# Self-attention's program loads and splits its weights and sums its bias itself

## The diff under test

The two programs ahead of `self_phase` are gone. `self_phase` loads the weights, tables, one-hot array (in two halves) and constants on its own queue among the first two token loads. High parts are now made on ScalarE, low parts on VectorE, among the steps of the first unit (`opening(U, 0)`); the arrays as loaded stand in buffers that the first unit does not use yet. The bias is made by the same products and reductions, in the PSUM banks `t` and `o`, on TensorE ahead of the first unit's `VP0` and on VectorE ahead of its `X00`, with `QE6` moved ahead of it.

```diff
-def self_phase(nc, tag, x_in, x_out, ident, w, bias):
+def self_phase(nc, tag, x_in, x_out, ident, w, bias, w_in, plain, onehot_in, tables_in):
...
+        high = [w["qkv"][0][:, :, 1024 * n:1024 * n + 1024] for n in range(3)] + [w["o"][0][:, :, :]]
+
+        full = [probs[:, 2 * n:2 * n + 2, :, :].rearrange("p (c g) h k -> p c (g h k)", c=DC) for n in range(2)]
+        full += [vv[1][:, :, :], kT[1][:, :, :]]
+        low = [w["qkv"][1][:, :, 1024 * n:1024 * n + 1024] for n in range(3)] + [w["o"][1][:, :, :]]
+
+        def opening(U, r):
+            return U.i is None and U.r == r
...
             @block.sync
...
+                def load(n):
+                    sp.dma_start(full[n], w_in[n].rearrange("(c p) n -> p c n", p=P)).then_inc(s_w[n], 16)
...
                     if name == "LDX":
                         wait(sp, s_ln, U.nth(ago=2))
                         sp.dma_start(xs[u][:, :, :], token_rows(x_in, U.first(2), 2)).then_inc(s_x[u], 16)
+                        if opening(U, 0):
+                            sp.dma_start(ident, plain[0]).then_inc(s_id, 16)
+                            load(0)
+                            load(1)
+                        elif opening(U, 1):
+                            load(2)
+                            for t, src in enumerate(tables_in):
+                                sp.dma_start(table[ROWS * t:ROWS * t + ROWS, :], src).then_inc(s_tab, 16)
+                            for i in range(2):
+                                sp.dma_start(onehot[:, 64 * i:64 * i + 64, :], onehot_in[:, 64 * i:64 * i + 64, :]).then_inc(s_oh[i], 16)
+                            load(3)
+                            sp.dma_start(*plain[1]).then_inc(s_plain, 16)
...
             @block.tensor
...
+                def make_bias():
+                    pe.wait_ge(s_split, 5)
+                    for n in range(P // KB):
+                        if KB * n % 64 == 0:
+                            pe.wait_ge(s_oh[KB * n // 64], 16)
+
+                        wait(pe, s_bias, n - 1)
+                        for k in range(KB):
+                            mm = nc.tensor.matmul(bias_ps[n % 2][:, W3 * k:W3 * k + W3], onehot[:, KB * n + k, :],
+                                                  table_parts[:, :, :].rearrange("p n h -> p (n h)"), start=True, stop=True)
+                        mm.then_inc(s_bp, 1)
...
+                    if opening(U, 0):
+                        if name == "LNT":
+                            pe.wait_ge(s_id, 16)
+                        elif name in ("QP0", "QP4", "VP1", "WO0"):
+                            pe.wait_ge(s_wl[("QP0", "QP4", "VP1", "WO0").index(name)], 1)
+                        elif name == "VP0":
+                            make_bias()
...
             @block.scalar
...
+                def make_high(n):
+                    act.wait_ge(s_w[n], 16)
+                    nc.scalar.activation(high[n].bitcast(F32R), full[n], ACT.Copy).then_inc(s_wh[n], 1)
...
+                    if opening(U, 0) and name == "XH":
+                        make_high(0)
...
                         nc.scalar.activation(flat(xnT[0]).bitcast(F32R), m_ps[bank_of("LNT", U)][:, :], ACT.Copy).then_inc(s_xh, 1)
+                        if opening(U, 0):
+                            for n in range(1, 4):
+                                make_high(n)
...
             @block.vector
...
+                def make_low(n):
+                    dve.wait_ge(s_wh[n], 1)
+                    nc.vector.tensor_tensor(low[n].bitcast(F32R), full[n], high[n], ALU.subtract).then_inc(s_wl[n], 1)
+
+                def make_bias():
+                    dve.wait_ge(s_tab, 16 * len(tables_in))
+                    left = table
...
+                    for n in range(P // KB):
+                        dve.wait_ge(s_bp, n + 1)
+                        nc.vector.tensor_reduce(bias[:, :, KB * n:KB * n + KB].rearrange("p h k -> p k h"),
+                                                bias_ps[n % 2][:, 0:KB * W3].rearrange("p (k n h) -> p k h n", k=KB, n=3),
+                                                AX.X, ALU.add).then_inc(s_bias, 1)
+                    hold(s_bias, P // KB)
...
+                    if opening(U, 0) and name == "X00":
+                        copy_qk(6, U)
+                        make_bias()
...
                         nc.vector.tensor_tensor(flat(xnT[1]).bitcast(F32R), m_ps[bank_of("LNT", U)][:, :], flat(xnT[0]), ALU.subtract).then_inc(s_xl, 1)
+                        if opening(U, 0):
+                            make_low(0)
+                            make_low(1)
                     elif k == "Q" and name[1] == "E":
...
+                        if opening(U, 0) and name == "QE6":
+                            return
+                        copy_qk(int(name[2]), U)
+                        if opening(U, 0) and name in ("QE1", "QE5"):
+                            make_low(2 if name == "QE1" else 3)
...
-def bias_phase(nc, onehot_in, tables_in, bias):
...
-            load_split(nc, "attn0_weights", parts, [(ident[:, :], a["eye"]), (qmask[:, :], a["head_rows"])])
-            bias_phase(nc, a["bucket_onehot"], [a["L0_attn_rel_bias"], a["L0_attn_h_bias"], a["L0_attn_v_bias"]], bias)
-            self_phase(nc, "attn0", a["x"], x1, ident[:, :], {"qkv": qkv, "o": wo}, bias)
+            self_phase(nc, "attn0", a["x"], x1, ident[:, :], {"qkv": qkv, "o": wo}, bias,
+                       [a[name] for name in ("L0_attn_Wq", "L0_attn_Wk", "L0_attn_Wv", "L0_attn_Wo")],
+                       [a["eye"], (qmask[:, :], a["head_rows"])], a["bucket_onehot"],
+                       [a["L0_attn_rel_bias"], a["L0_attn_h_bias"], a["L0_attn_v_bias"]])
```

More of the change, by code:

```diff
@@ L707 @@
     "QE7 C11-1 ST1-2 QP6 OH0-1 N02-1 X00 T02-1 QE6 OL0-1 N12-1 LDR0-1 VP3 X10 S1")
-def self_phase(nc, tag, x_in, x_out, ident, w, bias):
+def self_phase(nc, tag, x_in, x_out, ident, w, bias, w_in, plain, onehot_in, tables_in):
+    KB = 8
+    ROWS = 32
+    NT = ROWS * len(tables_in)
+    W3 = 3 * HEADS
     HD = 64
@@ L768, in self_phase @@
         vv = [sb(f"v{u}", [P, 2, HEADS * HD]) for u in range(2)]
-        prob = [sb(f"prob{g}", [P, GH, P]) for g in range(4)]
+        probs = sb("prob", [P, 4, GH, P])
+        prob = [probs[:, g, :, :] for g in range(4)]
         nmax = [sb(f"nmax{g}", [P, GH]) for g in range(4)]
@@ L774, in self_phase @@
         oT = [sb(f"oT_{part}", [P, OC, P]) for part in ("high", "low")]
+        onehot = sb("onehot", [NT, P, P], BF16)
+        table = sb("table", [NT, HEADS])
+        rest = [sb(f"rest{i}", [NT, HEADS]) for i in range(2)]
+        table_parts = sb("table_parts", [NT, 3, HEADS], BF16)
         s_ps = [[pb(f"s{g}{j}") for j in range(2)] for g in range(2)]
@@ L779, in self_phase @@
         o_ps = pb("o")
+        bias_ps = [t_ps, o_ps]
         s_x = [sem(f"x_loaded{u}") for u in range(2)]
@@ L793, in self_phase @@
         s_var, s_rstd, s_ln = sem("variances_made"), sem("rstd_made"), sem("norms_made")
+        s_id, s_plain, s_tab = sem("identity_loaded"), sem("constants_loaded"), sem("bias_tables_loaded")
+        s_oh = [sem(f"onehot{i}_loaded") for i in range(2)]
+        s_w = [sem(f"weights{n}_loaded") for n in range(4)]
+        s_wh, s_wl = [sem(f"weight_highs{n}_made") for n in range(4)], [sem(f"weight_lows{n}_made") for n in range(4)]
+        s_split, s_bp, s_bias = sem("table_parts_made"), sem("bias_products_made"), sem("bias_summed")
         s_pow, s_stat, s_fence = sem("power_set"), sem("statistics_chain"), sem("fence")
@@ L816, in _ @@
                 run_plan(sp, emit, plan, UNITS)
+                sp.wait_ge(s_plain, 16)
                 for b in range(2):
@@ L967, in hold, with copy_qk @@
                     dve.sem_inc(s_fence, 1)
+                def make_low(n):
[4 more added lines that the diff above has]
+                    left = table
+                    for n in range(3):
+                        nc.vector.tensor_copy(table_parts[:, n, :], left[:, :]).then_inc(s_split, 1)
+                        dve.wait_ge(s_split, 2 * n + 1)
+                        if n < 2:
+                            nc.vector.tensor_tensor(rest[n][:, :], left[:, :], table_parts[:, n, :], ALU.subtract).then_inc(s_split, 1)
+                            dve.wait_ge(s_split, 2 * n + 2)
+                            left = rest[n]
+                    for n in range(P // KB):
[4 more added lines that the diff above has]
+                    hold(s_bias, P // KB)
+                def copy_qk(c0, U):
+                    u = U.u
+                    wait(dve, s_qp[c0], U.nth())
+                    t, ch = divmod(2 * c0, 8)
+                    dst = (qT, kT)[t][u]
+                    nc.vector.tensor_copy(dst[:, ch:ch + 2, :].rearrange("p c t -> p (c t)"), m_ps[bank_of(f"QP{c0}", U)][:, :]).then_inc(s_qe[c0], 1)
                 def emit(name, U):
                     u, k = U.u, name[0]
+                    if opening(U, 0) and name == "X00":
+                        copy_qk(6, U)
```

(4 more changed lines are left out.)

## What the kernel has to compute

```python
def _L0_attn_ref(hidden_states, Wq, Wk, Wv, Wo, rel_bias, h_bias, v_bias):
    ...
    q = (hidden_states @ Wq).reshape(b, s, H, DK)
    k = (hidden_states @ Wk).reshape(b, s, H, DK)
    v = (hidden_states @ Wv).reshape(b, s, H, DK)
    scores = jnp.einsum('bqhd,bkhd->bhqk', q, k)
    b1d, bh, bv = _bucket_indices(s)
    bias = rel_bias[b1d] + h_bias[bh] + v_bias[bv]
    scores = scores + jnp.transpose(bias, (2, 0, 1))[None]
    attn = jax.nn.softmax(scores.astype(jnp.float32), axis=-1).astype(scores.dtype)
    out = jnp.einsum('bhqk,bkhd->bqhd', attn, v).reshape(b, s, H * DK)
    return out @ Wo
...
x = x + _L0_attn_ref(_layernorm(x, axis=-1), L0_attn_Wq, L0_attn_Wk, L0_attn_Wv, L0_attn_Wo, L0_attn_rel_bias, L0_attn_h_bias, L0_attn_v_bias)
```

## Where the time went without the edit

| what | value |
|---|---|
| median of 3 runs | 4631.11 us |
| the profiled execution's own time | 4630.25 us |
| its span in the trace | 4628.6 us |
| TensorE matmul busy | 4229.8 us (91%) |
| VectorE busy | 3209.3 us (69%) |
| ScalarE busy | 2180.6 us (47%) |
| 0 to 58.5 us: TensorE busy | 7.59 us |
| 58.5 to 67 us: TensorE busy | 1.11 us |
| 67 to 100 us: TensorE, VectorE, ScalarE busy | 31.58, 17.52, 13.23 us |
| 100 to 135 us: TensorE, VectorE, ScalarE busy | 35.00, 17.61, 20.96 us |

### One profiled run, no edit

One profiled execution on the slowest core, in us unless ns is written; L12 is line 12 of the kernel. 1 busy time (PEld: TensorE's weight loads), 2 busy tenths in 40 slices (PEclk: granted clock), 3 DMA queues, 4 the chain that ended last, 5 costly groups with the idle time before them and its releaser, 6 DMA issues. The chain is left out here.

```text
span 4628.6 us, 113465 instructions
## 1 busy us (share of the span) xinstructions
PE 4229.8 (91%) x39303; PEld 3745.2 (81%) x39304; DVE 3209.3 (69%) x11566; ACT 2180.6 (47%) x5451; POOL 1528.8 (33%) x1545
## 2 busy tenths in 40 slices
PE   4999999999799999657999787999899999999998
PEld 4999999999688888546888676888778888888887
DVE  4555555555488888666776786999867767767776
ACT  2665666566467666301222344888643332333232
POOL 2222222222255555304564455888730000000000
PEclk9999999999999999757999898999999999999999
DMA  2000000000122222103333211222220000000000
GB/s 76 22 24 24 20 20 24 24 20 19 46 68 71 70 67 74 32 0 92 79 80 50 68 65 59 82 78 81 73 64 10 19 10 19 10 19 10 10 15 10
DMA packets 190319, 197.78 MB, mean 43 GB/s; under 512 B 18304, under 2 KB 180496, under 8 KB 189968
## 3 DMA queue, kind: packets, MB, share of 16 engines
q1 hardware_dynamic: 172912, 160.84, 11.4%
q0 software_dynamic: 17152, 33.57, 3.2%
HBM read 135.62 MB, written 58.72 MB: 42 GB/s over the span
## 5 line engine op out<-in xcount | busy, mean ns | idle before, releaser
L423 POOL TENSOR_TENSOR xattn_prob<-xattn_prob,xattn_nmax 128x512 f32<-128x512 f32 x512 | 533.4, 1053 | 335.7 <-DVE xattn_nmax L625 332.2
L625 DVE CUSTOM_DVE_ANT_0 xattn_prob<-xattn_s,xattn_maskadd 128x128 f32<-128x128 f32 x2048 | 454.8, 283 | 46.8 <-PE xattn_s L486 39.3
L586 ACT ACTIVATE xattn_probT<-xattn_t 128x512 f32<-128x512 f32 x512 | 305.7, 597 | 242.6 <-PE xattn_t L506 239.1
L2191 ACT ACTIVATE moe_hT<-moe_h 128x512 fp32r<-128x512 f32 x272 | 171.9, 632 | 504.8 <-DVE moe_h L2278 504.8
L936 ACT ACTIVATE attn_prob<-attn_prob,attn_nmax 128x128 f32<-128x128 f32 x1024 | 397.1, 397 | 17.8 <-DVE attn_nmax L976 17.8
L2293 DVE SCALAR_TENSOR_TENSOR moe_acc<-moe_d,moe_comb,moe_acc 128x256 f32<-128x256 f32 x960 | 397.0, 476 | 0.0
L834 POOL TENSOR_TENSOR attn_prob<-attn_prob,attn_rinv 128x512 f32<-128x512 f32 x256 | 259.8, 1041 | 401.7 <-DVE attn_rinv L982 401.7
L2151 PE MATMUL moe_d<-moe_wdown_high,moe_hT 128*128 128x256 f32 x1088 | 314.1, 289 | 36.3 <-DVE moe_acc L2293 35.1
L506 PE MATMUL xattn_t<-ident,xattn_prob 128*128 128x128 f32 x2048 | 328.1, 283 | 5.0 <-ACT xattn_probT L586 4.6
L572 ACT ACTIVATE xattn_prob<-xattn_prob 128x512 f32<-128x512 f32 x512 | 321.9, 629 | 8.7 <-POOL xattn_prob L423 8.7
L2280 DVE TENSOR_TENSOR moe_hT_lo<-moe_h,moe_hT 128x512 fp32r<-128x512 f32 x272 | 188.5, 693 | 189.8 <-ACT moe_hT L2191 189.8
(11 more groups left out here) (349 smaller groups left out, 13393.4 us busy)
## 6 DMA issues: line engine op xcount, KB each, us to landing
xattn_cs<-ctx SPq DMA_DIRECT2D x64, 256.0 KB, 3.4
x_after_xattn<-xattn_xout SPq DMA_DIRECT2D x128, 128.0 KB, 2.1
expert_w_full<-L_ffn_W SPq DMA_DIRECT2D x16, 1024.0 KB, 6.3
attn_xs<-x SPq DMA_DIRECT2D x32, 256.0 KB, 2.7
attn_xres<-x SPq DMA_DIRECT2D x64, 128.0 KB, 2.1
x_after_attn<-attn_xout SPq DMA_DIRECT2D x64, 128.0 KB, 1.7
xattn_xs<-x_after_attn SPq DMA_DIRECT2D x32, 256.0 KB, 2.7
xattn_maskraw<-mask_Bx1xSxS_ik SPq DMA_DIRECT2D x64, 128.0 KB, 2.3
```

The source lines that it names most:

```text
L423: nc.gpsimd.tensor_tensor(prob[g][:, hs, :], prob[g][:, hs, :], nmax[g][:, hs].unsqueeze(2).to_broadcast([P, 4, P]), ALU.subtract).then_in ...
L586: nc.scalar.activation(probT[g % 2][h][:, :, :].rearrange("p h q -> p (h q)"), t_ps[:, :], ACT.Copy).then_inc(s_ptc, 1)
L625: nc.vector.tensor_tensor_reduce(out=prob[g][:, head, :], in0=s_ps[g % 2][head // 4][:, P * (head % 4):P * (head % 4) + P], in1=maskadd[u] ...
```

## On the chip

The kernel now needs 0.77% less time.

The changed kernel takes 4598.88 us (median of 4 runs, 4593.17 to 4599.76) against 4633.49 us for the kernel before (4 runs, 4630.63 to 4636.75), timed beside it. The medians differ by 34.6 us; the ratio, estimated from the single runs, is 0.9923, with a 95% interval of 0.9908 to 0.9939, which is 36 us faster, between 28 and 43. The forecast was 4594 us, between 4587 and 4604.

What follows compares the result with a forecast made beforehand. Only the head of the program was taken to bound the kernel where the change acts, with TensorE hardly idle afterwards. Gain 57.6 - 3 - 4.5 - 13 = 37 us, so 4594 us, between 4587 and 4604.

Steps and rivals of the forecast that it cites:

- The head: Start of the kernel: removing the weight and bias programs and their barriers moves the token load from 58.47 to about 0.9 us, gaining 57.6.
- The first product: First unit's start: the first product also waits for Wq's load, rounding on ScalarE and remainder on VectorE, about 3 us more.
- The output weights behind the one-hot array: First unit: queued last, they land near 31 us and delay ScalarE's first copy of values; TensorE and VectorE stand about 4.5 us.
- The sums: First unit: bias sums hold the score step 10 us, plus about 3 until TensorE's next bank is free; 13 us in all.
- The splits of the table: VectorE's splits of the bias table in the first unit: about 1 us, counted within the 10 us of bias on the path.
- what would make it 4600: the clock: First unit: if TensorE's clock falls in the stalls, the kernel takes 4600 us instead of 4594.
- The slower case: Start of the kernel: loads, rounding, remainders, normalising and bias run in series, about 66 us before first score, 4639 us; slower 0.02.

## Looking back

### Why the prediction was right

The main cause: the changed kernel drops two programs that ran ahead of self-attention, in which TensorE was busy for only 7.6 of 58.5 us, and lets the first unit (the first two blocks) start at once; that is worth 57.6 us. The first unit then gives back 22.6 us, because the work that those programs did now stands partly in its own path, above all the sums of the bias. 35.0 us are left when the first product of probabilities and values starts (70.9 us against 105.9), and TensorE, hardly idle from there on, carries them to the end of self-attention (36.1 us). The kernel's time fell by 36 us (28 to 43). Two runs show that both halves matter: with the weights alone moved the lead at that product was 21.6 us, with the bias alone 17.0 us.

Point by point:

- **The head, 57.6 us removed.** This held exactly: the first token load is issued at 0.88 instead of 58.47 us.
- **The first product, 3 us later for the rounding and the remainder (the low part) of the query weights.** This was too small: 4.7 us were lost. The load let ScalarE begin only at 8.78 us, and the rounding of 1.91 us stands ahead of its copy of the transposed tokens, which came 9.7 us after the token load instead of 7.1; the remainder, 2.28 us on VectorE, came behind that.
- **Not in the sum: 1.5 us between the first product and the first scores.** In that stretch VectorE makes the value weights' remainder (2.28 us) between two copies that TensorE's banks wait for, and TensorE's products speed up from 0.41 to 0.28 us a little later than before, 8.2 us after the first one against 7.1. Two runs separate them. In both the products sped up within 3.7 us: with the bias alone moved, and so without that remainder, the stretch took 12.47 us; with the sums left out, and with the remainder, 13.45 us. So the remainder is worth about 1.0 us, and 0.5 us is left for the clock.
- **The output weights behind the one-hot array, 4.5 us.** The mechanism held and the landing was right (31.4 us, forecast near 31), but only 2.7 us were lost: TensorE stood 1.53 us for the copy of values and 0.74 us for a copy on VectorE behind the remainder. With that load issued ahead of the array the first product of probabilities and values came 3.8 us earlier, 0.8 us of which stood at the first scores already. The forecast added this term to the two above it, but they overlap: the landing is fixed, so a later first product shortens the wait for it. With the sums left out the first scores came 2.5 us earlier and the wait grew to 4.83 us. What counts is the whole ahead of the sums: 9.0 us lost, 7.5 forecast.
- **The sums, 13 us.** This was nearly right: 12.0 us between the last projection ahead of them and the first behind. The reductions ran from 40.98 to 49.65 us, and TensorE's next projection started 2.8 us behind them, at 52.48, when exponentials and the copy behind them had freed its bank (3 was forecast). The splits of the table, 1 us in the forecast, cost nothing: VectorE made them from 36.78 to 37.76 us while TensorE worked on projections. With the sums left out and the bias a constant, the first product of probabilities and values came 12.2 us earlier (58.7 against 70.9 us), though that run lost 1 us more ahead of their place.
- **Not in the sum, but named as what would make it 4600: the clock.** The granted clock fell during the sums, so that the products behind them ran at the half rate until about 56.5 us; that took another 1.6 us.

So 22.6 us were given back where 3 + 4.5 + 13 = 20.5 were forecast: 1.5 us more ahead of the sums, 1.0 us less for them, 1.6 us more for the clock. The mechanism held; that the sum came within 2 us owes something to errors that cancel.

Of the 4.9 us between 4594 and 4598.9 us, 2.4 us lie in the starting point: the forecast subtracts from 4631.11 us, and the kernel before took 4633.49 us when both were timed. As a gain, 37 us were forecast and 36 (28 to 43) measured. The rest, and those 2 us too, are within what the stretch behind self-attention scatters. From the first product of probabilities and values to the end, the six profiled executions took 4515.5 to 4526.4 us: 4522.7 before, 4526.4 changed, 4518.3 and 4523.1 with one half each, 4515.5 without the sums, 4525.7 with the output weights first. The first layer's experts (from the making of the routing's index to the next step's first token load) took 443.0 us before and 442.6 to 442.9 us in three of the others, but 445.9 changed and 446.0 with the output weights first. Whether those 3 us belong to a shifted start or to chance was not tried.

The lead also shrinks right behind the last product of probabilities and values, from 36.1 to 32.9 us at the first scores of cross-attention. Half of that is the last output projection: its last product starts 6.1 us behind the last product of probabilities and values, where it was 4.5 us before, and in the changed kernel the mean granted clock was 0.72 from 1185 to 1191 us, against 1.00 from 1221 to 1226 us before. The other four variants show the same 5.8 to 6.1 us. The other half is the start of cross-attention, 25.2 us from the first load of its weights to its first scores against 23.7, with a mean granted clock of 0.55 against 0.59. Why the clock was lower in these stretches was not tried.

The slower case, in which loads, rounding, remainders, normalising and sums run one behind the other for 66 us before the first score, at 4639 us, did not come: the first scores started at 29.57 us and the score step that needs the bias at 49.97 us, since the loads ran beside the projections and ScalarE and VectorE shared the splitting. Its 4639 us do not follow from its terms either: they include normalising, so their counterpart before is at least the 67.0 us up to the first product, and 66 us would have meant no slower kernel.

### What to carry to other kernels

Here two programs that only prepared operands cost their whole length, 57.6 us, because a barrier stood behind each, however little their engines did; moved into the first turn of the loop behind them, they cost 22.6 us, what their consumers waited for and 1.6 us of a lower clock. So list, for each piece moved, the step that needs it first, and put that step's wait in the sum, not the piece's duration: 1 MB of weights that landed 24 us after its issue cost 2.7 us, and reductions of 9 us with no slack in front of their consumer cost 12. Where two pieces end at one step, only the later one counts, so their waits are not added. A piece also delays what stands behind it in its engine's own order: a rounding of 1.9 us ahead of the copy of the tokens held that copy back by 2.6 us. The order of the loads on one queue belongs to the change too: what an engine needs in its program order must not land behind a large array that is needed later.

### What the runs showed of the hardware

The one-hot array moved at about half the rate of the weights, on DMA engines that were just as busy. In the rates by slice of the changed kernel the weights ran at 386 to 426 GB/s and the array, from about 14 us on, at 184 to 264; the busy share of the DMA engines was 1.09 from 6.5 to 14 us at 402 GB/s and 0.99 from 14 to 27.5 us at 222 GB/s. The array's rows are 16 KB in each of 96 partitions, those of the query, key and value weights 4 KB in 128; which of these matters was not tried. The Trainium skill ("DMA: Bandwidth & Descriptors", Queues, rings and completion order) states that each DMA engine consumes its descriptors in ring order; the runs agree, with 23.9 us to land for the output weights behind the array and 14.1 us ahead of it.

The granted clock fell while TensorE still worked, in the middle of the sums. A group of eight products took 0.37 us up to 45.78 us and 0.50 us from 46.24 us on, as the timeline of TensorE in the changed kernel shows:

```profile
45.78 0.37 PE L908 MATMUL attn_t<-attn_table_parts,attn_onehot 96*128 96x48 bf16 x8 [0.26 <-DVE bias L1059]
46.24 0.50 PE L908 MATMUL attn_o<-attn_table_parts,attn_onehot 96*128 96x48 bf16 x8
```

The first projection behind them took 0.79 us, against 0.50 us for the first one ahead of them at 36.32. The records of the granted clock hold 1.0 and 0.5 only, 2.4 and 1.2 GHz, so the means of 0.81 in the 10 us with the sums (40 to 50 us) and 0.67 in the 10 us behind them are mixtures. Ahead of the fall TensorE had run groups of eight such products with waits for VectorE of 0.19 to 0.53 us between pairs of groups. The Trainium skill ("TensorE: Matmul & The Clock Gate", What's actually happening) names the same two levels and states that the half rate is the default and that activity releases it.

How soon the first unit's products reached full rate differed from kernel to kernel: 7.1 us after the first product before, 8.2 us in the changed kernel, 9.2 us with the weights alone, 7.7 us with the output weights first, and within 3.7 us in the other two. That moved the first scores by up to 2.4 us: with the same remainders in the first unit, the stretch from the first product to them took 15.80 us with the weights alone and 13.45 us with the sums left out.

Rounding the weights on VectorE beside GpSimd was dear in the kernel before: one cast of 128x2048 took 1.23 us alone and 5.28 us while GpSimd made two remainders in 10.84 us (4.49 us for one alone), as its timeline shows:

```profile
5.99 1.23 DVE L166 CAST wqkv_high<-attn_weights_full 128x2048 fp32r<-128x2048 f32 x1 [5.99 <-DMA attn_weights_full<-L_attn_Wq]
...
12.96 10.84 POOL L173 TENSOR_TENSOR wqkv_low<-attn_weights_full,wqkv_high 128x2048 fp32r<-128x2048 f32 x2 [1.16 <-DVE wqkv_high L166]
14.16 5.28 DVE L166 CAST wo_high<-attn_weights_full 128x2048 fp32r<-128x2048 f32 x1 [0.15 <-DMA attn_weights_full<-L_attn_Wo]
```

The Trainium skill ("SBUF — State Buffer", Who interferes with whom) states that a cast can take a pair of ports that VectorE shares with GpSimd, and that whichever of the two comes second then waits for the whole instruction of the other; the rows agree. The changed kernel splits each array without GpSimd, with 1.91 us on ScalarE and 2.28 us on VectorE.
